# A gated dense layer's first chunks placed between the last expert blocks of a routed layer

**Profiler page.** One profiled execution on the slowest core, in us unless ns is written; L12 is line 12 of the kernel. 1 busy time (PEld: TensorE's weight loads), 2 busy tenths in 40 slices (PEclk: granted clock), 3 DMA queues, 4 the chain that ended last, 5 costly groups with the idle time before them and its releaser, 6 DMA issues.

```text
span 514.8 us, 7849 instructions
## 1 busy us (share of the span) xinstructions
PE 482.9 (94%) x2754; PEld 414.0 (80%) x2754; DVE 317.2 (62%) x850; ACT 214.0 (42%) x444; POOL 147.2 (29%) x154
## 2 busy tenths in 40 slices
PE   8898977994889899999999999999999999999996
PEld 7787867893879678888987888897888888788886
DVE  3988855872668577548456874537677633745433
ACT  4569924671547695621254221126222133621210
POOL 1677674647562141101071110126011101000000
PEclk9989997997799999999999999999999999999999
DMA  8967432795572558422041220005032002021101
GB/s 290 339 251 245 156 93 83 211 290 167 166 220 94 177 185 268 148 81 61 22 143 43 64 78 24 1 1 163 22 102 62 1 1 81 2 77 66 42 1 47
DMA packets 34480, 58.81 MB, mean 114 GB/s; under 512 B 4545, under 2 KB 18369, under 8 KB 34370
## 3 DMA queue, kind: packets, MB, share of 16 engines
q1 hardware_dynamic: 29776, 47.12, 27.9%
q0 software_dynamic: 3840, 10.49, 7.2%
q10 hardware_dynamic: 818, 0.61, 0.4%
HBM read 47.85 MB, written 14.42 MB: 121 GB/s over the span
## 4 chain that ended last, share of the span: by engine, by line
PE 77%; DVE 4%; another core or an unknown queue 3%; ACT 2%; issue 2%; DMA 1%; POOLq 0%
PE bank L2038 23%; PE bank L2039 23%; PE bank L2010 6%; PE bank L2007 5%; PE bank L1613 3%; PE bank L1615 3%; PE bank L1614 3%; PE bank L2071 3%; PE bank L2070 3%; PE bank L1850 2%; PE bank L1853 1%; DVE turned L1019 1%; ACT xb L1429 1%; DMA xg_more<-xb_dram,perm 1%
## 5 line engine op out<-in xcount | busy, mean ns | idle before, releaser
L1587 ACT ACTIVATE sg<-bank,colv 128x512 f32<-128x512 f32 x64 | 44.1, 690 | 177.2 <-PE bank L2039 177.2
L2038 PE MATMUL bank<-Ah,Wr 128*128 128x512 f32 x256 | 100.3, 392 | 0.6 <-DVE sg L1296 0.6
L2038 PE MATMUL bank<-Bh,Wr 128*128 128x512 f32 x256 | 99.9, 390 | 0.0
L2039 PE MATMUL bank<-Bl,Wr 128*128 128x512 f32 x256 | 99.7, 389 | 0.0
L2039 PE MATMUL bank<-Al,Wr 128*128 128x512 f32 x256 | 99.7, 389 | 0.0
L2038 PEld LDWEIGHTS bank<-Ah,Wr 128*128 128x128 f32 x256 | 48.0, 188 | 11.9 <-DVE sg L1296 1.4
L2039 PEld LDWEIGHTS bank<-Bl,Wr 128*128 128x128 f32 x256 | 48.1, 188 | 9.8
L2038 PEld LDWEIGHTS bank<-Bh,Wr 128*128 128x128 f32 x256 | 48.1, 188 | 9.8
L2039 PEld LDWEIGHTS bank<-Al,Wr 128*128 128x128 f32 x256 | 48.1, 188 | 9.7
L1313 DVE CAST Ah<-sg 128x512 fp32r<-128x512 f32 x32 | 13.6, 426 | 60.1 <-ACT sg L1587 60.1
L1613 PE MATMUL bank<-EL,turned 128*128 (+1 forms) x133 | 42.7, 321 | 1.2 <-issue 0.9
(11 more groups left out here) (295 smaller groups left out, 1036.9 us busy)
## 6 DMA issues: line engine op xcount, KB each, us to landing
Wraw<-panels SPq DMA_DIRECT2D x44, 256.0 KB
stage<-panels SPq DMA_DIRECT2D x44, 256.0 KB
ES<-experts SPq DMA_DIRECT2D x16, 384.0 KB, 5.7
ys_dram<-yb SPq DMA_DIRECT2D x47, 128.0 KB
ys_dram<-x SPq DMA_DIRECT2D x1, 1920.0 KB, 8.8
X<-x SPq DMA_DIRECT2D x3, 512.0 KB, 7.8
xb_dram<-xb SPq DMA_DIRECT2D x3, 512.0 KB, 4.5
out<-outb SPq DMA_DIRECT2D x3, 512.0 KB
```

Source lines behind the costliest of these rows:

```text
L1587: eng.activation(sg[:, (8 * layer + m) % 3, :], bank[m % 4][:, :], ACT.Gelu, scale=colv[:, c + m:c + m + 1]).then_inc(f_act[m], 1)
L2038: mm(bank[m % 4][:, :], Wr[:, base:base + P], h[0][:, k, :], start=k == 0, stop=False)
L2039: ins = mm(bank[m % 4][:, :], Wr[:, base:base + P], h[1][:, k, :], start=False, stop=k == FK - 1 and not general)
```

**Old kernel.**

| | before |
|---|---|
| timed executions | 500.42, 785.72, 494.7 us; median 500.42 us |
| profiled execution, span from first to last instruction | 514.8 us (the page lists no other time of its own) |
| mean granted TensorE clock in it | 0.973 of full speed |
| TensorE busy | 482.9 us, 94% of the span |
| VectorE, ScalarE, GpSimd busy | 62%, 42%, 29% |
| DMA | 58.81 MB, mean 114 GB/s |

**Task.**

```python
x = x + tanh(g_xattn[0]) * L0_xattn(layernorm(x), ctx, ctx)
x = x + tanh(g_ffn[0])   * L0_ffn(layernorm(x))      # softmax gate, top 2 of 16 experts, silu(x w1) * (x w3) @ w2
x = x + tanh(g_xattn[1]) * L1_xattn(layernorm(x), ctx)
x = x + tanh(g_ffn[1])   * L1_ffn(layernorm(x))
...
def L1_ffn(x):
    h = silu(tlin(x, w1_w, w1_s)) * tlin(x, w2_w, w2_s)   # the "first layer", 8 chunks of 128 columns
    h = gelu(tlin(h, h1_w, h1_s))
    h = gelu(tlin(h, h2_w, h2_s))
    return tlin(h, w3_w, w3_s)
```

**Patch.** The first layer of group 0 leaves the dense net's loop. Chunks 0 to 4 stand behind blocks 40, 42, 44, 46 and 48 on all engines, chunks 5 to 7 behind the last block; they use PSUM banks 7 and 4 (5 and 6 for chunk 6), and a buffer `first_gate` of their own. To free a bank, block transposes use two banks in place of three from block 30 on. The eight result gathers of group 0, until now one behind every one or two row gathers, stand two behind each of the row gathers 30 to 33. The adds move from steps 25, 28, 31, 36 to 27, 28, 30, 31, and the last transposes of the group from step 47 to 38. Only 8 panels are loaded beside the blocks; panels 8 and on are loaded behind them into slots laid out anew, and ScalarE rounds them in the chunks 6 and 7 and in the second layer. Some waits of SyncE, GpSimd and ScalarE on the splitting of expert weights go.

```diff
@@ -49,14 +49,15 @@
 ROOT_SEED, NEWTON = float(0x5F3759DF), 3
 NBLK = T * TOPK // P + E - 1
 LATE = 16
-NRAW = 16
+NRAW = 8
 PAN_AT = 8
 
 FILL_AT = (10, 11)
 DVE_LOW_AT = (5, 7, 9, 11)
 
 PERM_AT = 2
-FIRST_PAN = NRAW + (3 * 4 * 4 * 256) // (4 * 512)
+SLOTS = NPAN + 4096 * 4 // PANEL
+HID_A = NRAW
 DVE_PAN = 8
 POOL_EL = 12
 EL_CUT = 2
@@ -64,14 +65,17 @@
 NREST = NBLK - E
 JW = DK * P + H
 
-Y_AT = (28, 29, 31, 32, 34, 35, 37, 38)
-ROOT2_AT, ROW_AT, ROOT3_AT = (37, 45), (38, 45), (44, 46)
-ADD_AT, STAT_AT = (25, 28, 31, 36), (26, 29, 33, 37)
-TURN3_AT, HIGH3_AT, LOW3_AT, PART_AT, X3_AT = (30, 37), (31, 38), (32, 39), (33, 40), (34, 41)
-NORM_AT, TURN4_AT, HIGH4_AT, LOW4_AT = (43, 45), (44, 47), (45, 48), (46, 48)
+Y_AT = (30, 30, 31, 31, 32, 32, 33, 33)
+ROOT2_AT, ROW_AT, ROOT3_AT = (32, 35), (33, 37), (36, 40)
+ADD_AT = (27, 28, 30, 31)
+LOW3_AT, X3_AT, NORM_AT, LOW4_AT = (29, 32), (30, 34), (33, 37), (34, 38)
+TURN3_AT, PART_AT, TURN4_AT = (29, 32), (30, 33), (34, 38)
+HIGH3_AT, HIGH4_AT = (29, 32), (34, 38)
+CHUNK_AT = (40, 42, 44, 46, 48)
+RING2 = 30
 
 PAN_DVE = tuple(range(16, 24))
-RESIDUAL_AT = (12, 13, 14, 15, 27, 30, 38, 40, 44, 47)
+RESIDUAL_AT = (12, 13, 14, 15, 24, 25, 39, 41, 43, 45)
 NXG = 6
 DOWN = 4
 NCHK = 11
...
@@ -345,9 +354,17 @@
 
         lo_ready, lo_used = sem("lo_ready"), sem("lo_used")
 
-        bank_t, bank_gu = [bank[0], bank[1], bank[4]], [bank[2], bank[3]]
-
-        bank_y, bank_first = [bank[6], bank[5]], bank[7]
+        bank_gu, bank_y = [bank[2], bank[3]], [bank[6], bank[5]]
+        bank_half = [bank[7], bank[4]]
+        bank_first = [[bank[5], bank[6]] if m == FK - 2 else [bank[7], bank[4]] for m in range(FK)]
+
+        def bank_t(n):
+
+            return bank[n % 2] if n >= RING2 else (bank[0], bank[1], bank[4])[n % 3]
+
+        def slot(w):
+
+            return w if w < NRAW else w + NPAN - LATE - NRAW if w < NPAN - 4 else w - NPAN + 4 + HID_A + 16
 
         def turned_pair(n):
 
...
@@ -479,23 +497,15 @@
 
                     eng.wait_ge(dve_perm, 3)
                     eng.wait_ge(dve_stored, 1)
-                    eng.wait_ge(pool_el, EL_CUT * POOL_EL)
-                    eng.wait_ge(dve_el, E - POOL_EL)
                     eng.wait_ge(act_setup, ACT_LATE + 2)
-                    for b in range(2):
-                        eng.wait_ge(dma_xb[b], 16 * rows_stored[b])
 
                 if i in panel_at:
                     load_raw(eng, panel_at.index(i))
 
 
-            eng.wait_ge(n_T4, 2)
-            for b in range(4):
-                eng.wait_ge(dma_ys[b], 16 * len(range(b, NBLK, 4)))
-
             eng.wait_ge(b_y, NBLK)
             for n in range(NRAW, NPAN):
-                if n == FIRST_PAN:
+                if n == NPAN - 4:
 
                     eng.wait_ge(f_pe[FK - 1], 1)
                 load_raw(eng, n)
...
@@ -665,19 +675,13 @@
 
 
                     eng.wait_ge(dve_stored, 1)
-                    _, stored_n = nc.values_load_multi_w_load_instructions(
-                        stored[0:1, 0:4], engines=(mybir.EngineType.Pool,), min_val=16 * (E // 4),
-                        max_val=16 * (NBLK // 4 + 1), skip_runtime_bounds_check_because="DVE counts the blocks")
+                    stored_n = [eng.value_load(stored[0:1, b:b + 1], min_val=16 * (E // 4), max_val=16 * (NBLK // 4 + 1)) for b in range(4)]
                     for b in range(4):
                         eng.wait_ge(dma_ys[b], stored_n[b])
                     eng.sem_inc(pool_step, 1)
                     eng.wait_ge(pool_step, 4)
 
-                    eng.wait_ge(dve_el, E - POOL_EL)
-                    for b in range(2):
-                        eng.wait_ge(dma_xb[b], 16 * rows_stored[b])
-                if i in Y_AT:
-                    gather_rows(0, [Y_AT.index(i)])
+                gather_rows(0, [n for n in range(TOPK * TG) if Y_AT[n] == i])
 
                 for q in range(2):
                     if i == ROOT2_AT[q]:
...
@@ -1188,6 +1192,25 @@
                 for j in (2 * q, 2 * q + 1):
                     eng.tensor_scalar(xn_first[:, j, :], X[:, j, :], mv[:, 3, j, 0:1], rstd[:, 3, j:j + 1],
                                       ALU.subtract, ALU.mult).then_inc(n_xn, 1)
+
+            def first_up(m):
+
+                eng.wait_ge(f_act[m], 2)
+                eng.scalar_tensor_tensor(first_gate[:, m, :], bank_first[m][1][:, :], colv[:, C_S2 + m:C_S2 + m + 1],
+                                         first_gate[:, m, :], ALU.mult, ALU.mult).then_inc(f_h[m], 1)
+
+            def first_low_part(m):
+                eng.wait_ge(f_hh[m], 1)
+                eng.tensor_tensor(hA[1][:, m, :], first_gate[:, m, :], hA[0][:, m, :].bitcast(F32),
+                                  ALU.subtract).then_inc(f_hl[m], 1)
+
+            def first_chunk(m):
+
+                first_up(m)
+                if m > 0:
+                    first_low_part(m - 1)
+                if len(RESIDUAL_AT) + m < NT:
+                    residual(len(RESIDUAL_AT) + m)
 
             for i in range(NBLK + 2):
                 if i < 2:
...
@@ -1220,23 +1243,27 @@
                     residual(RESIDUAL_AT.index(i))
 
                 for q in range(2):
-                    for j in (2 * q, 2 * q + 1):
-                        if i == ADD_AT[j]:
-                            row_added(0, j)
-                        if i == STAT_AT[j]:
-                            row_statistics(0, j)
-                            if j % 2:
-                                variance_half(2, q)
-                    if i == LOW3_AT[q]:
-                        low_half(q, n_h3, n_l3)
-                    if i == X3_AT[q]:
-                        x3_half(q)
-                    if i == X3_AT[q] + 1:
-                        statistics3_half(q)
                     if i == NORM_AT[q]:
                         normalise4_half(q)
                     if i == LOW4_AT[q]:
                         low_half(q, n_h4, n_l4)
+                for q in range(2):
+                    for j in (2 * q, 2 * q + 1):
+                        if i == ADD_AT[j]:
+                            row_added(0, j)
+                            row_statistics(0, j)
+                            if j % 2:
+                                variance_half(2, q)
+                        if i == LOW3_AT[q] and j % 2 == q:
+                            low_half(q, n_h3, n_l3)
+                    if i == X3_AT[q]:
+                        x3_half(q)
+                        statistics3_half(q)
+                if i in CHUNK_AT:
+                    first_chunk(CHUNK_AT.index(i))
+            for m in range(len(CHUNK_AT), FK):
+                first_chunk(m)
+            first_low_part(FK - 1)
             own.done()
 
             def x2(g):
...
@@ -1539,7 +1561,23 @@
             def high_half(q, ready, done_sem):
                 _, cs = halves(q)
                 eng.wait_ge(ready, q + 1)
-                eng.activation(xTh_first[:, :, cs], half_turned(), ACT.Copy).then_inc(done_sem, 1)
+                eng.activation(xTh_first[:, :, cs], half_turned(q), ACT.Copy).then_inc(done_sem, 1)
+
+            def first_high_part(m):
+                eng.wait_ge(f_h[m], 1)
+                if m == FK - 2:
+
+                    for b in range(4):
+                        eng.wait_ge(dma_ys[b], 16 * len(range(b, NBLK, 4)))
+                eng.activation(hA[0][:, m, :], first_gate[:, m, :], ACT.Copy).then_inc(f_hh[m], 1)
+
+            def first_chunk(m):
+
+                eng.wait_ge(f_pe[m], 1)
+                eng.activation(first_gate[:, m, :], bank_first[m][0][:, :], ACT.Silu,
+                               scale=colv[:, C_S1 + m:C_S1 + m + 1]).then_inc(f_act[m], 1)
+                if m > 0:
+                    first_high_part(m - 1)
 
             for i in range(NBLK + DOWN):
                 if i <= PERM_AT:
...
@@ -1557,12 +1595,19 @@
                         high_half(q, n_T, n_h3)
                     if i == HIGH4_AT[q]:
                         high_half(q, n_T4, n_h4)
-                if NBLK - 5 <= i < NBLK:
-                    round_panels(1)
+                if i in CHUNK_AT:
+                    first_chunk(CHUNK_AT.index(i))
+
+            for m in range(len(CHUNK_AT), FK):
+                if m == FK - 1:
+                    round_panels(2)
+                first_chunk(m)
+            first_high_part(FK - 1)
+            round_panels(2)
 
             def ffn(g, more):
                 g3 = 3 * g
-                for m in range(FK + 1):
+                for m in range(FK + 1 if g else 0):
                     if m < FK:
                         eng.wait_ge(f_pe[m], g3 + 1)
 
...
@@ -1901,10 +1944,27 @@
                 eng.wait_ge(n_l3, q + 1)
                 for j in (2 * q, 2 * q + 1):
                     for k in range(DK):
-                        ins = three(bank_first[:, (j % 2) * D:(j % 2 + 1) * D],
+                        ins = three(bank_half[q][:, (j % 2) * D:(j % 2 + 1) * D],
```

(90 more changed lines are left out.)

26 lines of the change are left out of this document (9 added, 17 removed).

**Forecast.** The prediction took TensorE to bound the kernel where the change acts. It summed -3 + 2 - 10 + 3 = -8 us, from 500.4 to 492 us, with a range of 482 to 503 us.

**Outcome.** New time over old: 1.0237, so slower.

| | before | after | ratio (95% interval) |
|---|---|---|---|
| first comparison | 499.5 us | 508.8 us (505.36 to 511.02) | 1.0237 (1.0162 to 1.0312) |
| repeated on another chip | 495.5 us | 504.74 us (501.55 to 509.76) | 1.0141 (1.0082 to 1.0200) |

The change made the kernel slower, by 1.4 to 2.4%. The ratios compare fast executions only (785.72 us of before and 509.76 us of after are slow ones), so they are not the quotients of the medians.

A forecast was written before the change was run, and what follows sets the result against it.

The forecast's parts named there:

- The relief of the gather stretch (-10 us): Blocks, 120 to 130 us: eight panel loads and GpSimd's 3.27 us wait go away; counted as 10 us saved.
- one part of GpSimd's program (+3 us): Blocks: three gathers per block, 15 us on GpSimd, mostly absorbed by a six-block lead, leaving a 2 to 4 us wait.
- The overlap (-3 us): Handover to dense layers: five of eight chunks between blocks 40 to 48 fill TensorE's idle time, about 3 us.
- The late panels (+2 us): Second layer: panels 8 to 15 load only behind the blocks, two chunks cover the first two; charged 2 us.
- The prediction's other side: Blocks: GpSimd's burst and normalisation steps hold VectorE, TensorE 6 us beyond the lead, no relief: 505 us (over 2% slower: 0.11).

**Why the prediction was wrong.**

The prediction was 492 us, 8 us faster, with a range to 503 us; the time was 504.74 to 508.8 us. The main cause is in GpSimd's program: the earlier steps of group 0, on top of the result gathers, make the row gathers late, and that costs 3 to 4 us in the blocks. Next to it, 2.7 to 3.0 us are lost in the second layer, where VectorE stands for copies loaded behind the weights. Step by step:

**The relief of the gather stretch (-10 us) was not there to be had.** This is the step that failed. In the one profile of the kernel before, TensorE worked only 2.61 of 10 us at 120 to 130 us, and the prediction took that for a cost of the kernel and of its DMA traffic. A second profile of the kernel before, in which only GpSimd's reading of four block counts was altered, is of a run of 494.16 us and has no such stall: full clock in the blocks, and 8.09 and 7.22 of 10 us of work in the two windows at 105 to 125 us. From the first block to the second layer it took 92.0 us, and 102.9 us in the first profile. The unaltered kernel's timed runs on the same chip, with a median of 495.31 us, agree with the second. The traffic did fall with the change (a DMA share of 0.51 at 115 to 125 us, against 0.78 in that second profile), and bought nothing. The warning stood in the first profile's page: a span of 514.8 us where two of three timed runs took 494.7 and 500.42 us.

**The main cause was put down to one part of GpSimd's program (+3 us).** The prediction charged the result gathers two at a time. The size was near, as the longest wait for rows was 3.1 to 3.2 us; but by the prediction's own figures, 15 us of gathers against 5.6 us of blocks and a lead of 8.4 us, 1.0 us is left and not 2 to 4. And with the first layer behind the blocks and the normalisation steps as before, those pairs cost nothing: 496.54 us against 496.79 us with the old places. What costs is the earlier mixing and normalisation, which the first layer beside the blocks needs. With the first layer behind the blocks and the gathers in pairs, the new steps took 501.78 us and the old ones 496.54 us, and TensorE from the first to the last block product 79.5 and 76.5 us. GpSimd has a share in those steps, two kinds of root and the addition of a row, now placed among the row gathers that the blocks live on. With the new steps VectorE waited 3.97 us for the addition (0.2 us in the kernel before), TensorE 3.25 us for a row gather issued behind two result gathers and that addition, and then GpSimd 3.91 us for a variance that VectorE made late, with the next row gather behind it. With GpSimd's share alone taken away (its waits and two additions of 1.3 us, which were left out) that kernel took 497.38 us, and TensorE from the first to the last block product 75.9 in place of 79.5 us. But with four of the eight result gathers left out and the new steps kept, the changed kernel's blocks were 4.0 us shorter as well (85.2 for 89.2 us): it is the steps and the result gathers together, in one stretch of GpSimd's program, that cost.

The Trainium skill, page "TensorE: Matmul & The Clock Gate", the table at its head, lists the queues of ScalarE, VectorE and GpSimd as strictly first in, first out. The trace agrees: in the kernel with the new steps and the first layer behind the blocks, the row gather of 127.67 us starts 0.2 us behind the end of the root at 126.75 us that had waited 3.91 us. From the issue of the late row gather to the transpose that needed it were 2.87 us (120.63 to 123.50 us). The Trainium skill's page "DMA: Bandwidth & Descriptors", section on the anatomy of one DMA on the gpsimd path, gives a fit of 2.0 us plus bytes over 436e3 per us, for 128 KB an estimate of 2.3 us. The trace's 2.87 us is 0.6 us above it, with TensorE waiting all that time.

**The waits were longer, and the clock fell behind them.** Between 60 and 250 us the kernel before, in its second profile, waits 5.9 us for gathered rows in nine waits, the longest 1.3 us, and the clock stayed full in its blocks. The changed one waits 7.6 us in nine waits, the longest 3.2 us. In its first profile TensorE was busy for 1.8 of the 6 us at 122 to 128 us, and then the granted clock was 0.50, the lower of its two levels (1.2 in place of 2.4 GHz), at 128 to 132 us, with a mean of 0.66 over 125 to 135 us. It fell again behind the 2.04 us wait for the second layer's outputs, to 0.91 over 205 to 225 us; in the second profile of the changed kernel, where that wait was 1.7 us, it stayed full. Whether the one long wait or the waits close together made it fall was not told apart.

**The overlap (-3 us) was over-sized.** Five chunks beside the blocks in place of behind them are worth at most 0.9 us: from the first block to the second layer it takes 96.4 us with all eight chunks behind the blocks, 96.8 us in the changed kernel, and 95.5 us in the changed kernel with three loads of copies issued earlier. TensorE's idle at the end of the blocks was there, but in its place came 1.5 us of waits for `first_gate`, since all chunks but one share one pair of banks, and 0.7 us for a rounded panel.

**The late panels (+2 us) cost in other places.** The first two panels held the second layer up by 0.7 us only. But the loads into `stage`, second copies of the panels that VectorE compares with the rounded ones, stand behind 36 panel loads in place of 28, while the second layer starts sooner against them: VectorE waited 9.18 us for its first comparison and held the second layer's outputs back, 2.7 to 3.0 us on TensorE. With three stage loads issued earlier the part from the second layer to the end fell to 328.2 us, from 331.2 and 333.1 us. Another 1.3 us is the last panel's rounding, which now ends where the last product wants to start; this one was read from the traces and not undone.

**The sum.** In the repeated profiles the changed kernel's span is 10.3 us longer: 4.8 us in the blocks and the first layer, 4.8 us from the second layer on (2.7 + 1.3 us of it in the two waits named), 0.7 us ahead of the blocks. The prediction's other side, GpSimd's burst and the compressed steps holding the engines, was priced at 505 us, and came: through the steps on top of the burst, and through the late copies, which it did not name.

**What to carry to other kernels.**

Before a stall in a profile is put into a sum, hold the span against the timed runs; a profile that is longer than them by the size of the stall does not show the kernel's own cost. When work is moved earlier on the bottleneck engine, follow what must move with it on the engine that feeds the bottleneck: here a root and an addition of about 1 us each, on top of the result gathers, ahead of a row gather in a strict program order and waiting for another engine, cost more than the overlap could give. And a load queue filled in order ties together things that have nothing to do with one another: a comparison that nobody waits for held up a layer because its copy came behind the weights.

**What was not expected of the hardware.**

In the second profile of the kernel before, nine waits for rows with a sum of 5.9 us between 60 and 250 us left the granted clock at full speed; in the changed kernel a wait of 3.2 us, shortly behind one of 1.2 us, was followed by a fall to 1.2 GHz, so that the window of 125 to 135 us has a mean of 0.66. Two executions of the changed kernel differed by 4.1 us before the first expert block: its first block product came at 78.2 us in one profile, with a granted clock of 0.66 at 20 to 35 us, and at 74.1 us in the other, with 1.00 there.
